# Where the four-tap convolution of keys and queries is computed: inside the projecting matmuls, or on ScalarE and VectorE in PSUM one turn ahead

### What does this kernel compute?

```python
q = silu(_dwconv_causal(x @ Wq.T, q_conv_w))     # 256 columns, 4 taps, per column
k = silu(_dwconv_causal(x @ Wk.T, k_conv_w))     # 256 columns
v = silu(_dwconv_causal(x @ Wv.T, v_conv_w))     # 512 columns
decay = jnp.exp(-jnp.exp(A_log) * jax.nn.softplus(x @ Wa.T + dt_bias))
...
kn = k_t / (jnp.linalg.norm(k_t, axis=-1, keepdims=True) + EPS_NORM)
qn = q_t / (jnp.linalg.norm(q_t, axis=-1, keepdims=True) + EPS_NORM)
```

### What was edited?

For keys and queries PE multiplies by the plain weights, one matmul for each of the four blocks, and does so in the turn ahead (`pre`), between the third and the fourth block of values of the turn in work. ACT copies the projected blocks to SBUF (`u`, with the last three time steps of the slice before in front) and then multiplies the blocks in PSUM by the last tap. DVE adds the other three taps to them in PSUM, in twelve instructions, ahead of its products for `kq`. The taps are loaded as columns. Values and decays are computed as before.

```diff
-        cq, ck, cv = sb("pr_cq", [P, TAPS, KD]), sb("pr_ck", [P, TAPS, KD]), sb("pr_cv", [P, TAPS, VD])
+        cv, taps = sb("pr_cv", [P, TAPS, VD]), sb("pr_taps", [P, 2, HH, TAPS])
+        u = sb("pr_u", [P, 2, 4, (PAD + PCH) * B])
...
+        CONV = 4 * (TAPS - 1)
...
+            for a, src in enumerate((w["q_conv_w"], w["k_conv_w"])):
+                for h in range(HH):
+                    sp.dma_start(taps[:, a, h, :], src[:, h * P:(h + 1) * P].rearrange("t p -> p t"),
+                                 allow_slow_non_contiguous=True).then_inc(weights_in, 16)
...
                 if mid:                                   # ACT
-                    act.wait_ge(kq_ps, mid.count())
+                    act.wait_ge(conv_done, mid.count(CONV))
                     act.activation(sg[:, :, :], ps[:, 0:4, :], ACT.Sigmoid).then_inc(kq_sig, 1)
...
                     value_sigmoid(mid, 2)
                     upper_parts(mid, 1)
+                if pre:
+                    if post:
+                        act.wait_ge(conv_done, post.count(CONV))
+                    if mid:
+                        act.activation(u[:, pre.slot, :, 0:PAD * B], u[:, mid.slot, :, PCH * B:(PAD + PCH) * B], ACT.Copy)
+                    act.wait_ge(u_ps, pre.count())
+                    act.activation(u[:, pre.slot, :, PAD * B:(PAD + PCH) * B], ps[:, 0:4, :], ACT.Copy).then_inc(u_ready, 1)
+                    act.wait_ge(u_ready, pre.count())
+                    for n in range(4):
+                        act.activation(ps[:, n, :], ps[:, n, :], ACT.Copy,
+                                       scale=taps[:, n // HH, n % HH, TAPS - 1:TAPS]).then_inc(last_tap, 1)
+                if mid:
                     value_sigmoid(mid, 3)
                     upper_parts(mid, 2)
...
                     values(mid, 2)                        # DVE
                     values(mid, 3)
-
+                if pre:
+                    for tap in range(TAPS - 1):
+                        for n in range(4):
+                            if tap == 0:
+                                dve.wait_ge(last_tap, pre.count(4, n + 1))
+                            else:
+                                dve.wait_ge(conv_done, pre.count(CONV, 4 * (tap - 1) + n + 1))
+                            nc.vector.scalar_tensor_tensor(out=ps[:, n, :], in0=u[:, pre.slot, n, tap * B:(tap + PCH) * B],
+                                                           scalar=taps[:, n // HH, n % HH, tap:tap + 1], in1=ps[:, n, :],
+                                                           op0=ALU.mult, op1=ALU.add).then_inc(conv_done, 1)
+                if mid:
                     if post:
                         dve.wait_ge(kq_stored, post.count(4 * 16))
...
                 if mid:                                   # PE
-                    pe.wait_ge(z_ready, mid.count())
-                    for n, (c, h) in enumerate(((cq, 0), (cq, 1), (ck, 0), (ck, 1))):
-                        for tap in range(TAPS):
-                            last = nc.tensor.matmul(ps[:, n, :], c[:, tap, h * P:(h + 1) * P],
-                                                    zc[:, mid.slot, tap * B:(tap + PCH) * B],
-                                                    start=(tap == 0), stop=(tap == TAPS - 1))
-                    last.then_inc(kq_ps, 1)
...
                     values(mid, 2)
+                if pre:
+                    pe.wait_ge(z_ready, pre.count())
+                    if mid:
+                        pe.wait_ge(kq_silu, mid.count())
+                    for n, (m, h) in enumerate(((wq, 0), (wq, 1), (wk, 0), (wk, 1))):
+                        last = nc.tensor.matmul(ps[:, n, :], m[:, h * P:(h + 1) * P], zc[:, pre.slot, PAD * B:(PAD + PCH) * B],
+                                                start=True, stop=True)
+                    last.then_inc(u_ps, 1)
+                if mid:
                     values(mid, 3)
```

More of the change, by code:

```diff
@@ L1134, in projections @@
         z_in, z_ready = sem("pr_z_in"), sem("pr_z_ready")
-        kq_ps, kq_sig, kq_silu, kq_sq, ss_ps, inv_ready, inv_ps, kq_ready = sem("pr_kq_ps"), sem("pr_kq_sig"), sem("pr_kq_silu"), sem("pr_kq_sq"), sem("pr_ss_ps"), sem("pr_inv_ready"), sem("pr_inv_ps"), sem("pr_kq_ready")
+        u_ps, u_ready, last_tap, conv_done = sem("pr_u_ps"), sem("pr_u_ready"), sem("pr_last_tap"), sem("pr_conv_done")
+        kq_sig, kq_silu, kq_sq, ss_ps, inv_ready, inv_ps, kq_ready = sem("pr_kq_sig"), sem("pr_kq_silu"), sem("pr_kq_sq"), sem("pr_ss_ps"), sem("pr_inv_ready"), sem("pr_inv_ps"), sem("pr_kq_ready")
         d_ps, du_ready, de_ready, ln_ready, dl_ready, d_ready = sem("pr_d_ps"), sem("pr_du_ready"), sem("pr_de_ready"), sem("pr_ln_ready"), sem("pr_dl_ready"), sem("pr_d_ready")
@@ L1140, in projections @@
         block = ctx.enter_context(nc.Block())
-        NW = 7 + 2 * J
+        NW = 5 + 2 * HH + 2 * J
+        CONV = 4 * (TAPS - 1)
         @block.sync
@@ L1146, in _ @@
                 sp.dma_start(dst, src).then_inc(weights_in, 16)
-            for dst, src, n in ((cq, w["q_conv_w"], KD), (ck, w["k_conv_w"], KD), (cv, w["v_conv_w"], VD)):
-                sp.dma_start(dst[:, :, :], bc(src.unsqueeze(0), P, TAPS, n)).then_inc(weights_in, 16)
+            sp.dma_start(cv[:, :, :], bc(w["v_conv_w"].unsqueeze(0), P, TAPS, VD)).then_inc(weights_in, 16)
+            for a, src in enumerate((w["q_conv_w"], w["k_conv_w"])):
+                for h in range(HH):
+                    sp.dma_start(taps[:, a, h, :], src[:, h * P:(h + 1) * P].rearrange("t p -> p t"),
+                                 allow_slow_non_contiguous=True).then_inc(weights_in, 16)
             for j in range(J):
@@ L1196, in _ @@
                 diagonal(pool, link, spread[:, n, :, :], -RN * n, [[-REP, J], [0, RN]])
+            pool.memset(u[:, 0, :, 0:PAD * B], 0.0)
             pool.drain().then_inc(consts_ready, 1)
@@ L1265, in _ @@
             dve.wait_ge(weights_in, NW * 16)
-            for c, m, n in ((cq, wq, KD), (ck, wk, KD), (cv, wv, VD)):
-                nc.vector.tensor_tensor(c[:, :, :], c[:, :, :], bc(m[:, :].unsqueeze(1), P, TAPS, n), ALU.mult)
+            dve.wait_ge(consts_ready, 1)
+            nc.vector.tensor_tensor(cv[:, :, :], cv[:, :, :], bc(wv[:, :].unsqueeze(1), P, TAPS, VD), ALU.mult)
             nc.vector.tensor_copy(wa_rep[:, :, :, :], bc(wa[:, :].rearrange("p (h j) -> p h j", h=HH).unsqueeze(3), P, HH, J, RN)).then_inc(taps_ready, 1)
```

### What does the profiler show before the change?

How to read it: one execution, slowest core, us unless ns; L and a number is a source line. 1 busy time by engine, 2 the same in 40 slices (tenths; PEclk the granted TensorE clock), 3 DMA queues, 4 the chain that set the end, 5 groups by cost and what they waited for, 6 DMA issues and landing times. The chain is left out here.

```text
span 6294.5 us, 115375 instructions
## 1 busy us (share of the span) xinstructions
PE 4993.4 (79%) x33372; PEld 2672.5 (42%) x33372; DVE 4608.0 (73%) x7307; ACT 3510.4 (56%) x6232; POOL 3930.9 (62%) x3099
## 2 busy tenths in 40 slices
PE   5777777757777499986999999999999966667777
PEld 2333333335555233333444444444444434545554
DVE  7999999969898444445777777777777753368987
ACT  4555555523333266655777777777777754423333
POOL 4555555545554222226999999999999965545554
PEclk8889888988888699998999999999999987778888
DMA  0000000000000222222111111111111123300000
GB/s 14 7 7 7 7 6 7 5 16 10 13 10 10 77 73 86 86 87 77 30 29 37 32 31 29 31 40 30 29 30 39 30 55 84 77 18 13 10 13 7
DMA packets 564253, 205.05 MB, mean 33 GB/s; under 512 B 405880, under 2 KB 533050, under 8 KB 563514
## 3 DMA queue, kind: packets, MB, share of 16 engines
q1 hardware_dynamic: 561410, 194.55, 12.5%
q10 hardware_dynamic: 2304, 4.22, 0.2%
HBM read 110.51 MB, written 92.07 MB: 32 GB/s over the span
## 5 line engine op out<-in xcount | busy, mean ns | idle before, releaser
L1499 POOL TENSOR_TENSOR rc_faded<-rc_state,rc_dc 128x768 f32<-128x768 f32 (+1 forms) x2048 | 2128.3, 1060 | 140.6 <-ACT rc_state L1592 27.8
L1532 DVE TENSOR_TENSOR rc_arg<-rc_faded,rc_ps 128x768 f32<-128x768 f32 (+1 forms) x2048 | 1397.2, 682 | 598.8 <-PE rc_ps L1623 598.8
L1592 ACT ACTIVATE rc_state<-rc_arg 128x768 f32<-128x768 f32 (+1 forms) x2048 | 1177.9, 621 | 554.6 <-DVE rc_arg L1532 554.6
L292 POOL TENSOR_TENSOR ss_prod<-ss_state,ss_c_all 128x512 f32<-128x512 f32 x512 | 659.1, 1298 | 539.3 <-ACT ss_c_all L315 287.0
L1623 PE MATMUL rc_ps<-rc_delta,rc_kt 32*128 32x256 f32 x8192 | 735.3, 428 | 183.3 <-DVE rc_delta L1522 110.2
L680 POOL TENSOR_TENSOR f_pv<-f_s,f_v 128x2048 f32<-128x2048 f32 x128 | 576.1, 4501 | 249.6 <-ACT f_s L719 249.3
L1614 PE MATMUL rc_ps<-rc_state,rc_kq 128*32 128x256 f32 x8208 | 654.7, 391 | 0.5 <-ACT rc_state L1592 0.5
L945 PE MATMUL f_ps<-f_qk,f_ident 128*128 128x256 f32 x2048 | 567.2, 439 | 97.4 <-DVE f_qk L825 94.8
L389 DVE TENSOR_TENSOR_SCAN ss_state<-ss_dA,ss_ps 128x512 f32<-128x512 f32 x512 | 618.9, 1211 | 0.5
L483 PE MATMUL ss_ps<-ss_prod,ss_ident 128*128 128x512 f32 x1024 | 553.4, 671 | 0.0
L1632 PE MATMUL rc_ps<-rc_ident 128*128 128x128 f32 x3072 | 547.9, 301 | 0.0
(11 more groups left out here) (249 smaller groups left out, 8163.1 us busy)
## 6 DMA issues: line engine op xcount, KB each, us to landing
sq_d<-rc_delta SPq DMA_DIRECT2D x2048, 8.0 KB
rc_vc<-v_d SPq DMA_DIRECT2D x408, 64.0 KB, 2.3
v_d<-pr_parts SPq DMA_DIRECT2D x384, 64.0 KB
po_s<-sq_d SPq DMA_DIRECT2D x128, 128.0 KB, 3.3
rc_kc<-k_d SPq DMA_DIRECT2D x35, 256.0 KB, 2.6
rc_qc<-q_d SPq DMA_DIRECT2D x35, 256.0 KB, 2.9
rc_dc<-d_d SPq DMA_DIRECT2D x34, 256.0 KB, 3.3
f_xt<-x SPq DMA_DIRECT2D x32, 256.0 KB, 2.9
```

The lines of the kernel that those rows point to most:

```text
L292: pool.tensor_tensor(prod[:, k % RP, :], state[:, k % RS, :], c_all[:, n % RC, :], ALU.mult).then_inc(prod_ready, 1)
L1499: pool.tensor_tensor(faded[:, h, c0:c1].rearrange("p (g v) -> p g v", v=RV), state[:, h, c0:c1].rearrange("p (g v) -> p g v", v=RV), bc(dc ...
L1532: nc.vector.tensor_tensor(arg[:, h, c0:c1].rearrange("p (b w) -> p b w", b=n), faded[:, h, c0:c1].rearrange("p (b w) -> p b w", b=n), ps[: ...
L1592: act.activation(state[:, h, COLS[p][0]:COLS[p][1]], arg[:, h, COLS[p][0]:COLS[p][1]], ACT.Tanh).then_inc(state_ready, 1)
```

### What were the times without the change?

| what | value |
|---|---|
| median of 3 runs | 6304.71 us (6299.03 to 6304.88) |
| profiled execution, its own time | 6296.61 us |
| span of the profile | 6294.5 us |
| stage `projections`, PE's first to last matmul start | 2184.1 to 2815.7 us |
| busy in 2300 to 2400 us | PE 93.18, ACT 60.96, DVE 44.09, POOL 23.98 us |
| granted TensorE clock there | 0.95 |
| ACT before `zc` (L1239), waiting for the load `zb`, 2240 to 2790 us | 23.1 us in 14 waits, the longest 2.7 |
| PE before L1365, waiting for `inv` of DVE, same stretch | 50.5 us in 14 waits |
| SP before the stores of the values (L1163), waiting for POOL L1205, same stretch | 320.9 us in 14 waits |

### What was predicted before the run?

The ring from the stores through the load of `zb` to ACT's `zc` was taken to bound each turn; 39.6 us plus 4.6 on ACT and little from DVE gave about 44.5, 15 x 4.9 = 73 us more: 6375 us, between 6325 and 6430.

### Did it help?

New time over old: 1.0092, so slower.

After the change the kernel takes 6361.24 us (median of 4 runs, 6357.52 to 6365.1) against 6304.41 us before; the ratio is 1.0092, 95% interval 1.0075 to 1.011. The change makes the kernel slower by 56.8 us.

The account below looks back on a forecast made before the run.

Parts of the forecast that it names:

- Direction and mechanism: Whole kernel: slower, chance 0.86, because ACT's added instructions lengthen the ring through stores, load of `zb` and `zc`.
- the cost per turn: Each of 15 turns with a turn ahead: 39.6 us becomes about 44.5, 4.9 more, 73 us in all.
- a ring that already set the length of every turn: Stores to load to `zc`, 20.3 us, then ACT's square root, sigmoids and parts to the next last part, 19.3 us.
- PE was busy 93% of the time and not the limit: PE, busiest engine, waits for `inv` every turn and does not set its time; 10.5 us a turn less matmul work.
- the other side of the prediction: PE's own queue sets the turn; half its relief shows, 15 x 5 us less, about 6230 us; chance of faster 0.10.
- DVE's twelve instructions add little: DVE: twelve at about 0.7 us, 8.4 us, delay keys, decays and ACT's next sigmoid, adding little beyond the first ring.
- a second ring: From DVE's delayed keys and decays to ACT's next sigmoid; counted at about 44 us a turn after the change.
- 4.6 us for ACT's instructions: ACT, between square root and last parts: four-block copy about 1.9 us, four tap products about 0.6, padding copy 0.3.
- the meeting of the two rings: Second ring, about 44 us, adds little beyond the first; the turn becomes about 44.5 us.
- pure relief: PE: three quarters of two runs of 7.03 us, 10.5 us a turn, taken off outside the ring.
- A lower clock would push the time up: TensorE: longer PE idle times could lower its clock and push the time up; no size given.

Follow-up runs that it names:

- PE's part alone: Kernel after the change without DVE's twelve tap instructions and ACT's two copies and last tap, PE's four plain matmuls kept in the turn ahead: 41.78 us a turn, ratio 1.0048.

### Why was the prediction right, and where its sum was too large?

**What was forecast and what came.** 6375 us was forecast, between 6325 and 6430; 6361.24 us was measured. Direction and mechanism held; the cost per turn was put at 4.9 us and was 3.76.

**The main cause.** The change puts six instructions on ACT, 4.4 to 4.7 us a turn, into a ring that already set the length of every turn: ACT reorders a slice, splits the values, the last part releases 24 stores that take 12.35 us to issue, the next slice's load goes out behind them, and ACT waits for it. Adding six such instructions alone to the kernel before, on data that nobody reads, took the turn from 39.63 to 43.75 us and the time to 1.0106 of before; the whole change gave 43.39 us and 1.0092. The change without ACT's instructions but with DVE's was not run.

**PE was busy 93% of the time and not the limit: right.** With 12 of 16 matmuls for keys and queries left out, the kernel before took 39.40 us a turn instead of 39.63. With the load alone moved ahead of the stores, and all of PE's work kept, it took 36.89 us a turn and 0.9941 of the time. That also settles the other side of the prediction, by which PE's own queue set the turn and half of its relief would show, with about 6230 us. The Trainium skill, in "Perfetto Trace Analysis", section "Identifying the Most-Contended Engine", warns that the share of time in which matmuls are busy is no good measure of how close a kernel is to the roofline. The run with the load moved ahead agrees: from 2300 to 2700 us PE was busy for 373 instead of 363 us and had 911 instead of 846 matmul passes in the trace, so at 93 instead of 91% busy it did 8% more.

**DVE's twelve instructions add little: right.** They were priced at 8.4 us and took 8.0, in a second ring that was counted at about 44 us; how, the prediction does not show. That ring leaves ACT at the fourth block of values, behind the six new instructions, runs through DVE's taps and the decays, and comes back to ACT. Without the taps the turn stayed at 43.47 us; with the load moved ahead, and the taps left in, at 43.37; with both edits it fell to 39.47. So the taps are not free: the two rings tie, and either alone holds the turn about where it is. In the change itself the load lands 4.0 to 4.4 us after its issue, and `zc` starts 4.0 to 4.4 us after it.

**The term that was too large: 4.9 us more a turn.** The prediction added 4.6 us for ACT's instructions to a turn of 39.6, put some 0.3 on the meeting of the two rings, and came to 44.5; measured was 43.39. The second ring added nothing: alone, with the load moved ahead, it gives 43.37. The price of the instructions held, with 4.44 us in the middle one of fourteen turns and 4.73 in the longest. What the sum took for unchanged is the rest of the ring, and that came out shorter. The half from `zc` to the last part of the values grew by only 3.84 us, from 19.31 to 23.15 (middle of fourteen turns), mainly because it got 0.52 us back: before, POOL's subtraction for the last block of values ran into DVE's work on the decays and took 1.67 us; after, DVE's taps have pushed that work to later, and it takes 1.15. With the taps left out POOL took 1.67 us again, and this half 23.65. The other half, from the last part to the next `zc`, fell from 20.42 to 20.16 us (mean of the same turns). Most of that is two stores of decays, which the SyncE queue issues there in about 0.90 us instead of 1.08 to 1.16; why they are quicker was not tested.

**Not seen ahead: PE's new order has a price of its own.** The prediction counted PE as pure relief. With PE's part alone the turn was 41.78 us and the time 1.0048 of before, because the fourth block of values then stood behind matmuls that wait for the reordered slice; with that block put first, 39.22 us and 0.9982. In the change itself this price does not show: ACT waited for PE 0.3 us in all at its value blocks, over more than 500 us.

**A lower clock would push the time up: it fell, and no loss of time by it shows in the change.** The granted clock from 2300 to 2700 us went from 0.95 to 0.81 as PE idled more. It has a price in the second ring: in one turn the first two spreads of `inv` took 1.88 us at 1.00 (2.4 GHz), and the last two, after PE had idled for 9.32 us, 3.78 at 0.50 (1.2 GHz); DVE waited 1.99 us for these. But the ring through the stores holds the turn at 43.47 us without DVE's taps too, so hardly any of this can be in the total; no run changed the clock alone. Where the clock did bear on the turn was PE's part alone: there the four matmuls for keys and queries, for which the fourth block of values had to wait, took 6.38 us at 0.55 after an idle stretch of 4.77 us, against 3.43 us at 1.00 for the same four in the change.

### What carries over to other kernels?

Before moving work off the busiest engine, find the wait that recurs in every turn and follow it around to where it began; price what the change adds to that ring, look at what else on it the change moves, and count relief elsewhere as nothing until a run shows it. Where a load is issued by the queue that also issues a turn's stores, look at that order first: here moving one load gained 37 us, and leaving out 12 of 16 matmuls 9. When removing one suspect shows nothing, remove two together before acquitting either, because rings that tie hide each other.

### What did the runs show of the hardware?

DVE and POOL slow each other in some pairs of instructions. Before the change POOL's subtraction for the last block of values (L1203) starts in every turn while DVE's product for the decays (L1313, both operands in SBUF) runs, and DVE's scaling of the decays (L1316) starts while the subtraction runs:

```profile
2504.78 1.22 DVE L1313 SCALAR_TENSOR_TENSOR pr_du<-pr_du,pr_de 128x1024 f32<-128x1024 f32 x1 [2.51 <-ACT pr_de L1250]
...
2505.34 1.67 POOL L1203 TENSOR_TENSOR pr_rest<-pr_vv,pr_parts 128x512 f32<-128x512 f32 x1 [4.10 <-ACT pr_parts L1222]
...
2506.03 1.66 DVE L1316 TENSOR_SCALAR pr_du<-pr_du,pr_a_exp 128x512 f32<-128x512 f32 x2
```

After it (L1342, L1345, L1210) they meet in the last turn alone. The groups from 2240 to 2780 us before (busy us, mean ns of one; then idle before):

```profile
L1203 POOL TENSOR_TENSOR pr_rest<-pr_vv,pr_parts 128x512 f32<-128x512 f32 x55 | 70.3, 1278 | 374.6 <-ACT pr_parts L1222 374.6
...
L1316 DVE TENSOR_SCALAR pr_du<-pr_du,pr_a_exp 128x512 f32<-128x512 f32 x26 | 21.5, 867 | 0.5
```

and after:

```profile
L1210 POOL TENSOR_TENSOR pr_rest<-pr_vv,pr_parts 128x512 f32<-128x512 f32 x50 | 57.7, 1153 | 397.1 <-ACT pr_parts L1229 397.1
...
L1345 DVE TENSOR_SCALAR pr_du<-pr_du,pr_a_exp 128x512 f32<-128x512 f32 x24 | 10.6, 484 | 0.4
```

The means before mix two cases each: one subtraction of four took 1.67 us and the others 1.15; of the two scalings in a turn one took 1262 ns and the other 473 (the longest and the shortest of the 26, whose median of 868 lies half way between). After, the 24 of the same stretch took 478 to 488 ns. In all ten runs, the subtractions of this stage that took 1.67 us, 130 of them, are the ones that started while that product ran and went on into the scaling; none met only one of the two. DVE's taps and its other products, with one operand in PSUM, and its reciprocal ran beside POOL's subtractions and left them at 1.15 us. The Trainium skill, in "SBUF — State Buffer", section "SBUF: two separate sides", says that a DVE instruction in a two-port mode, or with two inputs in SBUF when GpSimd's reads SBUF too, and a GpSimd instruction shut each other out of a shared pair of ports, and that whichever starts first holds it for the whole instruction. The rows agree with that order: POOL is held up by a product that was already running, and a scaling by POOL. That the scaling runs in a two-port mode no row shows.

TensorE's granted clock was higher where PE idled less. With the load moved ahead in the kernel before, PE did the same work in shorter turns, idled for 26.7 instead of 36.9 of the 400 us from 2300 to 2700, and was granted 1.00 instead of 0.95. With PE's matmuls cut or moved it was 0.80 to 0.88. In one turn after the change PE idles for 9.32 us before the last two spreads of `inv` and for 4.64 us before the sums of squares, and both then run at 0.50, which is 1.2 GHz.
